# A weighted sum over a graph's edges, taken by strips of 128 receiving nodes with split fp16 products

### Which function is being tuned?

```python
dst, src = (edge_index[0], edge_index[1])     # edge_index = stack([src, dst])
messages = edge_weight[:, None] * X[src]
out = jax.ops.segment_sum(messages, dst, num_segments=X.shape[0])
```

### What was edited?

The weights' matrix is laid out anew in DRAM: 25 strips, one for each block of 128 receiving nodes. In a strip, partition p holds 27 runs of 128 cells, one run for each block of weighted rows; STRIP = 27 * 128 = 3456. `prepare` works out the new place (eleven operations in place of one), and the largest weight and the largest degree, from which `appnp` makes a scale `m.ws` for the weights and its inverse.

In `weighted_sum`, SyncE loads strip by strip into four buffers, and stores the x table behind the first. x is split once into a high and a low fp16 part (`xp`). For each strip, ScalarE writes the scaled high fp16 part of the matrix (`whi`), and VectorE the low one (`wlo`), less five of 27 blocks that GpSimd makes from strip 6 on, in two passes. There are three buffers for each part. TensorE takes each 128x128 piece of `whi`, then of `wlo`, as the stationary operand and passes the two halves of `xp`, 96 columns each. So sums stand with nodes as rows and need no turning. The norm of a group of five strips and the table's steps are issued between later strips, at lags that are written out. The small loads all go to ScalarE's queue, the edges' `dst` and `src` first and the source indices last; the squaring of the weights and the edge work come before the first strip's low part in VectorE's queue. GpSimd centres the source indices. The norms of a group reuse one small buffer.

```diff
+STRIP = MB * P
+STRIPS_IN, SPLITS = 4, 3
+BY_POOL, POOL_FROM = 5, 6
...
             do(nc.vector.tensor_tensor(dstf[:], dstf[:], away[:], ALU.add))
-            do(nc.vector.scalar_tensor_tensor(dstf[:], dstf[:], float(NP), srcf[:], ALU.mult, ALU.add))
...
+            do(nc.vector.tensor_copy(inti[:], dstf[:]))
+            do(nc.vector.tensor_scalar(dsti[:], inti[:], P - 1, None, ALU.bitwise_and))
+            do(nc.vector.tensor_scalar(inti[:], inti[:], 7, 7, ALU.logical_shift_right, ALU.logical_shift_left))
+            do(nc.vector.tensor_copy(dstf[:], inti[:]))
+            do(nc.vector.tensor_copy(away[:], dsti[:]))
+            do(nc.vector.scalar_tensor_tensor(dstf[:], away[:], float(STRIP), dstf[:], ALU.mult, ALU.add))
+            do(nc.vector.tensor_scalar(inti[:], srci[:], 7, None, ALU.logical_shift_right))
+            do(nc.vector.tensor_copy(away[:], inti[:]))
+            do(nc.vector.scalar_tensor_tensor(srcf[:], away[:], -float(P), srcf[:], ALU.mult, ALU.add))
+            do(nc.vector.tensor_tensor(dstf[:], dstf[:], srcf[:], ALU.add))
+            do(nc.vector.scalar_tensor_tensor(dstf[:], away[:], float(P * STRIP), dstf[:], ALU.mult, ALU.add))
...
+            do(nc.vector.tensor_reduce(m.emax[:, 0:1], emax[:], AX.X, ALU.max))
+            do(nc.vector.tensor_reduce(m.emax[:, 1:2], m.w[:], AX.X, ALU.max, apply_absolute_value=True))
+            do(nc.vector.tensor_reduce(m.emax[:, 2:3], m.deg[:], AX.X, ALU.max))
...
+            do(nc.vector.tensor_tensor(m.ws[:], m.alls[:, 1:2], m.alls[:, 2:3], ALU.mult))
+            scale_of(nc, do, m, m.ws[:], m.ws[:], m.wun[:])
+            do(nc.vector.tensor_scalar(m.wun[:], m.wun[:], 1.0 / XSCALE, None, ALU.mult))
...
+        mt = sb("weights", [P, STRIPS_IN, MB, P], F32)
+        whi, wlo = sb("weights_high", [P, SPLITS, MB, P], F16), sb("weights_low", [P, SPLITS, MB, P], F16)
+        xp = sb("x_parts", [P, MB, 2 * D], F16)
...
-            sp.dma_start(d.xt.rearrange("(i p) f -> p i f", p=P), m.x[:]).then_inc(xst, 16)
-            for k in range(MB):
-                if k >= R:
-                    sp.wait_ge(used, k - R + 1)
-                sp.dma_start(mt[:, k % R, :], rows[:, k, :]).then_inc(fetched[k % R], 16)
-                if k == 0:
-                    sp.dma_start(dsti[:], d.dst_s).then_inc(eld, 16)
-                    sp.dma_start(srcti[:], d.src_t.rearrange("t e -> (t e)").rearrange("(p c) -> p c", p=P)).then_inc(stl, 16)
-                if k == R + 1:
+            strips = d.mt.rearrange("(o p k c) -> p o k c", p=P, k=MB, c=P)
+            for o in range(NB):
+                if o >= STRIPS_IN:
+                    sp.wait_ge(low_v, o - STRIPS_IN + 1)
+                    if o - STRIPS_IN >= POOL_FROM:
+                        sp.wait_ge(low_g, o - STRIPS_IN - POOL_FROM + 1)
+                sp.dma_start(mt[:, o % STRIPS_IN, :, :], strips[:, o, :, :]).then_inc(fetched[o % STRIPS_IN], 16)
+                if o == 0:
+                    sp.dma_start(d.xt.rearrange("(i p) f -> p i f", p=P), m.x[:]).then_inc(xst, 16)
+                if o == 8:
                     sp.wait_ge(stm, 1)
                     sp.dma_start(d.srct.rearrange("(p c) -> p c", p=P), srct[:]).then_inc(sts, 16)
...
         def _(g):
+            do = Chain(g, gchain)
             g.wait_ge(xst, 16)
             for q in range(PARTS):
                 nc.gpsimd.indirect_dma_start(far[:, q, :], None, d.xt,
                                              bass.IndirectOffsetOnAxis(m.carried[:, q:q + 1], 0)).then_inc(farg, 16)
+            g.wait_ge(stl, 16)
+            do(nc.gpsimd.tensor_copy(srcf[:], srcti[:]))
+            nc.gpsimd.tensor_scalar(srct[:], srcf[:], -float(MID), None, ALU.add).then_inc(stm, 1)
+            g.wait_ge(stm, 1)
             g.wait_ge(farg, 16 * PARTS)
+            for o in range(POOL_FROM, NB):
+                g.wait_ge(high, o + 1)
+                g.wait_ge(summed, o - SPLITS + 1)
+                a = own(o)
+                kept = mt[:, o % STRIPS_IN, a:MB, :]
+                do(nc.gpsimd.tensor_scalar(kept, kept, m.ws[:], None, ALU.mult))
+                nc.gpsimd.tensor_tensor(wlo[:, o % SPLITS, a:MB, :], kept, whi[:, o % SPLITS, a:MB, :],
+                                        ALU.subtract).then_inc(low_g, 1)
...
+            def low_parts(g):
+                blk = blocks(g) if g < NEND else slice(NB, MB)
+                v.wait_ge(xhigh, g + 1)
+                rows = m.x[:, blk, :] if g < NEND else far[:]
+                nc.vector.scalar_tensor_tensor(xp[:, blk, D:2 * D], rows, XSCALE, xp[:, blk, 0:D], ALU.mult,
+                                               ALU.subtract).then_inc(xlow, 1)
...
+            def edge_ends():
+
+                v.wait_ge(eld, 16)
+                do(nc.vector.tensor_copy(dstf[:], dsti[:]))
+                do(nc.vector.memset(m.brk[:], 0.0))
+                do(nc.vector.tensor_tensor(m.brk[:, 1:T], dstf[:, 1:T], dstf[:, 0:T - 1], ALU.not_equal))
...
+            def square_weights():
+                v.wait_ge(wl, 144 + 32 * (LIMBS - 1))
+                pair = m.wmr[:, 0, :].rearrange("p (a f) -> p a f", f=D)
+                nc.vector.tensor_tensor(sqw[:, 0:2, :], pair, pair, ALU.mult).then_inc(squared, 1)
...
+            for g in range(NEND):
+                low_parts(g)
+            square_weights()
+            edge_ends()
+            low_parts(NEND)
+            stepped = 0
+            for o in range(NB + rows_at + 1):
+                if o < NB:
+                    v.wait_ge(high, o + 1)
+                    if o >= SPLITS:
+                        v.wait_ge(summed, o - SPLITS + 1)
+                    n = own(o)
+                    nc.vector.scalar_tensor_tensor(wlo[:, o % SPLITS, 0:n, :], mt[:, o % STRIPS_IN, 0:n, :], m.ws[:],
+                                                   whi[:, o % SPLITS, 0:n, :], ALU.mult, ALU.subtract).then_inc(low_v, 1)
+                if o == 2:
+                    bound_scales()
+                if o == 4:
+                    v.wait_ge(rooted, 1)
...
+                g = group_at(o, sums_ready)
+                if g is not None:
+                    v.wait_ge(summed, ENDS * (g + 1))
+                    nc.vector.scalar_tensor_tensor(sums[:, blocks(g), :], blocks_of(m.ps[:, g % 2, 0:ENDS * D]), m.wun[:],
+                                                   m.x[:, blocks(g), :], ALU.mult, ALU.add).then_inc(taken, 1)
                     v.wait_ge(taken, g + 1)
-                    centre(nc, do, m, sums, sq[:, blk, :], blk)
-                    variance(nc, m, blk)
-                if g >= 1:
-                    normalise(nc, v, do, m, m.x, sums, g - 1, ROOTS_SAGE + 3 * NEND)
+                    centre(nc, do, m, sums, sq[:], blocks(g))
...
+                g = group_at(o, rows_at)
+                if g is not None:
+                    normalise(nc, v, do, m, m.x, sums, g, ROOTS_SAGE + 3 * NEND)
...
 
-            a.dma_start(m.srci[:], d.src_s).then_inc(wl, 16)
...
                 a.dma_start(m.bias[:, k, :], d.bias[k].rearrange("(a f) -> a f", a=1).to_broadcast([P, D])).then_inc(wl, 16)
-            a.wait_ge(bounded, 1)
-            nc.scalar.activation(big[:], big[:], ACT.Sqrt).then_inc(rooted, 1)
-            a.wait_ge(whole, 1)
-            for q, n in CUTS[0::2]:
-                nc.scalar.activation(wide[:, q:q + n], m.ps[0:D, q // CW, 0:n], ACT.Copy).then_inc(wided, 1)
+            a.dma_start(m.srci[:], d.src_s).then_inc(wl, 16)
+            for g in range(NEND):
+                nc.scalar.activation(xp[:, blocks(g), 0:D], m.x[:, blocks(g), :], ACT.Copy, scale=XSCALE).then_inc(xhigh, 1)
+            for o in range(NB + rows_at + 1):
+                if o < NB:
+                    a.wait_ge(fetched[o % STRIPS_IN], 16 * (o // STRIPS_IN) + 16)
+                    if o >= SPLITS:
+                        a.wait_ge(highs_used, o - SPLITS + 1)
+                        a.wait_ge(low_v, o - SPLITS + 1)
+                        if o - SPLITS >= POOL_FROM:
+                            a.wait_ge(low_g, o - SPLITS - POOL_FROM + 1)
+                    nc.scalar.activation(whi[:, o % SPLITS, :, :], mt[:, o % STRIPS_IN, :, :], ACT.Copy,
+                                         scale=m.ws[:]).then_inc(high, 1)
+                if o == 0:
+                    a.wait_ge(farg, 16 * PARTS)
+                    nc.scalar.activation(xp[:, NB:MB, 0:D], far[:], ACT.Copy, scale=XSCALE).then_inc(xhigh, 1)
+                if o == 3:
...
+            def sum_strip(o, split, first, last):
+
+                out = m.ps[:, o // ENDS % 2, o % ENDS * D:(o % ENDS + 1) * D]
+                for k in range(MB):
+                    if first and o == 0:
+                        if k % ENDS == 0:
+                            pe.wait_ge(xlow, min(k // ENDS, NEND) + 1)
+                    for h in range(2):
+                        mm = nc.tensor.matmul(out, split[:, o % SPLITS, k, :], xp[:, k, h * D:(h + 1) * D],
```

(72 more changed lines are left out.)

208 lines of the change are left out of this document (92 added, 116 removed).

### What did one profiled run look like?

How to read it: one execution, slowest core, us unless ns; L and a number is a source line. 1 busy time by engine, 2 the same in 40 slices (tenths; PEclk the granted TensorE clock), 3 DMA queues, 4 the chain that set the end, 5 groups by cost and what they waited for, 6 DMA issues and landing times. The chain is left out here.

```text
span 2462.7 us, 56144 instructions
## 1 busy us (share of the span) xinstructions
PE 2054.2 (83%) x21375; PEld 1842.5 (75%) x21375; DVE 1627.3 (66%) x4661; ACT 874.7 (36%) x1203; POOL 1245.4 (51%) x973
## 2 busy tenths in 40 slices
PE   5294539999999999999978859969999969999972
PEld 4142229999999999999977724459989958899872
DVE  6897996555555555555745640077888857888877
ACT  0195530000000000000012100049999918999950
POOL 0380018777778777774000000007777764777763
PEclk9995559999999999999988879969999968999985
DMA  3397002232322223231000059524445423454531
GB/s 135 85 385 266 1 4 22 22 32 22 32 22 22 22 23 32 22 32 22 18 7 2 1 219 355 194 58 125 146 142 165 122 86 101 141 166 127 162 117 40
DMA packets 150939, 227.56 MB, mean 92 GB/s; under 512 B 87649, under 2 KB 109825, under 8 KB 147106
## 3 DMA queue, kind: packets, MB, share of 16 engines
q1 hardware_dynamic: 70994, 186.72, 21.0%
q0 software_dynamic: 74688, 28.51, 11.9%
q10 hardware_dynamic: 5008, 9.07, 1.2%
HBM read 123.37 MB, written 100.84 MB: 91 GB/s over the span
## 5 line engine op out<-in xcount | busy, mean ns | idle before, releaser
L587 PE MATMUL ps<-parts,at 128*128 128x192 f16 x11250 | 960.4, 249 | 52.1 <-DVEq L686 23.5
L587 PEld LDWEIGHTS ps<-parts,at 128*128 128x128 f16 x11250 | 947.0, 99 | 59.8 <-issue 54.3
L1379 POOL DMA_INDIRECT messages_c<-y_table,srci_sb x504 | 509.6, 1011 | 389.3 <-DMA y_table<-ytab 236.4
L628 POOL DMA_INDIRECT weight_matrix<-w,place x392 | 611.9, 1561 | 168.3 <-issue 95.6
L1588 PE MATMUL ps<-yparts,source_onehots_c 128*128 128x192 f16 x7000 | 618.0, 248 | 35.0 <-ACT picked_pairs_c L1419 24.1
L1588 PEld LDWEIGHTS ps<-yparts,source_onehots_c 128*128 128x128 f16 x7000 | 574.2, 98 | 63.0 <-ACT picked_pairs_c L1419 50.3
L707 DVE SCALAR_TENSOR_TENSOR t<-ps,coef,g 128x96 f32<-128x96 f32 x400 | 126.9, 317 | 280.0 <-PE ps L587 278.8
L1407 ACT ACTIVATE source_gaps_c<-sources_spread,unshift 128x1280 f16<-128x1280 f16 x216 | 295.0, 1366 | 19.6 <-ACT source_onehots_c L1410 10.4
L656 ACT ACTIVATE ea_limbs<-ea_in,ea_scale 128x392 f16<-128x392 f32 x32 | 19.9, 621 | 792.5 <-DMA ea_in<-in_eaT 767.3
L1410 ACT ACTIVATE source_onehots_c<-source_gaps_c 128x1280 f16<-128x1280 f16 x216 | 274.4, 1270 | 6.9
L1462 DVE TENSOR_SCALAR source_onehots_c<-sources_spread,shift 128x1280 f16<-128x1280 f16 x484 | 270.4, 568 | 0.4
(11 more groups left out here) (360 smaller groups left out, 1449.7 us busy)
## 6 DMA issues: line engine op xcount, KB each, us to landing
weight_matrix<-blank SPq DMA_DIRECT2D x27, 1600.0 KB
weights<-weight_matrix SPq DMA_DIRECT2D x27, 1600.0 KB, 10.0
run_max<-messages_c SPq DMA_DIRECT2D x28, 960.0 KB
ea_c<-edge_limbs SPq DMA_DIRECT2D x28, 896.0 KB
edge_limbs<-ea_limbs SPq DMA_DIRECT2D x128, 98.0 KB
run_max<-messages_c SPq DMA_DIRECT2D x28, 384.0 KB, 4.0
sources_spread<-sources_by_tile ACTq DMA_DIRECT2D x26, 320.0 KB, 3.3
messages_c<-y_table,srci_sb POOLq DMA_INDIRECT x504, 2.6
```

Of the source, the lines that this page charges most:

```text
L587: mm = nc.tensor.matmul(m.ps[:, bank, 0:2 * D], m.at[:, s, blk * P:(blk + 1) * P], parts[:, s, :], start=(s == 0), stop=(s == NB - 1))
L628: nc.gpsimd.indirect_dma_start(cells, bass.IndirectOffsetOnAxis(m.place[:, t:t + 1], 0), m.w[:, t:t + 1], None, compute_op=ALU.add).then_i ...
L1379: nc.gpsimd.indirect_dma_start(msg[:, k % 2, j, :], None, d.yt, bass.IndirectOffsetOnAxis(m.srci[:, k * TURN + j:k * TURN + j + 1], 0)).th ...
```

### What were the times without the change?

| What | us |
|---|---|
| runs: 2676.32, 2672.07, 2674.30; median | 2674.3 |
| profiled execution: span | 2462.7 |
| median of the runs less span | 211.6 |
| `weighted_sum`, first DMA issue to the next stage's first | 201.6 |

### What happened to the run time?

Run time went down by 1.3%.

The changed kernel takes 2637.95 us (median of 4 runs, 2633.34 to 2639.51), the kernel before 2673.19 beside it: a ratio of 0.9867, 95% interval 0.9853 to 0.9881, 35 us faster. The forecast was 2657, 17 us faster, in a range from 2640 to 2684.

The account below looks back on a forecast made before the run. TensorE's fp32 products were taken to set weighted_sum's pace. The new stage's steps, with 4 us for the clock, summed to an end at 1626.5 instead of 1643.6, 17 us earlier: 2657, range 2640 to 2684.

Parts of the forecast that it names:

- Off the path: Outside weighted_sum: prepare's added instructions (4.6 us), maxima, weights' scale and scatters taken as hidden, clearing as unchanged; cost 0.
- (a): Opening of weighted_sum: VectorE's wait for the small loads is over at 1464, bounds 1455 and 1472.
- (e): TensorE's clock in weighted_sum: 4 us allowed (0 to 12) for a granted clock below full speed.
- (d): Tail of weighted_sum: last low products, sums to variance, root, rows and the table, 16.3 us in all, to 1622.
- (b): VectorE's small work, 16 us, with six whole low halves (22.9) and the carried rows' (0.4): 39 us, to 1503.
- (c): Strips 6 to 24: VectorE's 83 us and GpSimd's passes, 1.8 us a strip, take turns: 103 us, to 1606.
- my formula of turns: Strips 6 to 24: VectorE's 83 us plus 19 times GpSimd's passes a strip, less 14 us without hindrance.
- the second rival: Strips 6 to 24: GpSimd's passes cost 2.9 us a strip, in turns with VectorE; time 2678; chance 0.24.
- The first: Strips 6 to 24: GpSimd and VectorE don't hinder each other, TensorE's 92 us set the pace; 2647; chance 0.24.
- The third: weighted_sum: TensorE is slower than its pairs in edge_conv; at half speed throughout 2750; chance 0.05.
- The fourth: Opening of weighted_sum doesn't shorten: small loads land at 1472, adding 8 us to whichever case holds; no chance of its own.
- One sign of being wrong: Wrong altogether if ScalarE waits for the strips' loads in strips 6 to 24, or VectorE for small loads past 1475.

### Why was the prediction right and wrong, step by step?

**Off the path: the step that failed.** "What the change does off the path" was costed at 0, instruction by instruction, and the instructions do cost next to nothing: appnp and sage kept their length, and so did prepare but for GpSimd's start (109.7 and 107.5 us with and without the 11 instructions, of which GpSimd's start explains 1.6). What was left out is what the edits change without an instruction of their own: the address of the blank tile (7 us in build_counts, shown by the move of 64 bytes alone) and the code that GpSimd finds loaded (6 to 7 us in prepare, shown by one instruction). "So clearing it is unchanged" was concluded from the number of cells; the clearing went from 373 to 396 GB/s. GpSimd's idle 8 us before its first fill stand in the trace of before; that the change would end them could not be read there. With these 13 to 14 us and the stage as forecast the time is 2643 to 2644, inside the range.

**The stage: 182.6 us, where 184.4 was the sum.** That it came so close is luck: (a) and (e) were 8 and 4 us too long, (d) 7 and (b) and (c) 2 each too short, and (c) had its mechanism wrong.

(a) 14.1 and not 21.9 us to the passed wait. Only two strips stood ahead of the small loads, as SyncE's issue of the second lasted until 11.4 us; the bounds (13 and 30 us) held.

(b) 40.7 us, forecast 39. The first low half came 9.3 and not 6 us behind the squares, as VectorE waited 3.3 us for the carried rows. The whole low half has the 3.8 us forecast, though its 1.04 ns a column stand in no row (rows 5 give 1.01 as a difference).

(c) 104.7 us, forecast 103, but not in the way forecast. GpSimd's passes cost 1.88 + 1.39 = 3.3 us even with no low half beside them, above the upper bound of 2.9: the fill was a poor stand-in for passes that read. By my formula of turns that is 83 + 19 x 3.3 - 14 = 132 us, and the kernel would have been slower, as the second rival says beyond 2.7 us. It was not, since only part of the passes falls on VectorE. The overlap was 83 + 63 - 105 = 41 us, not 14. The timeline shows how they share; first GpSimd, then VectorE, of the changed kernel:

```profile
1508.28 4.72 POOL L1105 TENSOR_SCALAR weights<-weights,weight_scale 128x640 f32<-128x640 f32 x1
1513.08 3.03 POOL L1106 TENSOR_TENSOR weights_low<-weights,weights_high 128x640 f16<-128x640 f32 x1
1516.09 4.71 POOL L1105 TENSOR_SCALAR weights<-weights,weight_scale 128x640 f32<-128x640 f32 x1
1520.89 1.89 POOL L1106 TENSOR_TENSOR weights_low<-weights,weights_high 128x640 f16<-128x640 f32 x1
```
```profile
1507.25 3.99 DVE L1193 SCALAR_TENSOR_TENSOR weights_low<-weights,weight_scale,weights_high 128x2816 f16<-128x2816 f32 x1 [0.21 <-DVE x_sb L188]
1511.17 3.68 DVE L1193 SCALAR_TENSOR_TENSOR weights_low<-weights,weight_scale,weights_high 128x2816 f16<-128x2816 f32 x1
1514.77 4.29 DVE L1193 SCALAR_TENSOR_TENSOR weights_low<-weights,weight_scale,weights_high 128x2816 f16<-128x2816 f32 x1
1518.98 0.70 DVE L1213 SCALAR_TENSOR_TENSOR y_sb<-ps,weight_unscale,x_sb 128x480 f32<-128x480 f32 x1
1519.72 0.65 DVE L172 TENSOR_REDUCE st<-y_sb 128x5 f32<-128x480 f32 x1
...
1521.56 1.74 DVE L175 TENSOR_TENSOR sq<-y_sb 128x480 f32<-128x480 f32 x1
```

Three low halves take 12.0 us and not 9.45: 2.5 us lost. Beside them two passes take 4.7 us in place of 1.9. The ends tell who goes first: a pass that begins beside a low half ends 1.75 us (first kind) or 1.26 us (second kind) after that low half, nearly its own length, here at 1513.00 after 1511.24 and at 1516.11 after 1514.85. So GpSimd is put off until the low half is through. A low half loses less here: at most 0.5 us beside a first pass and 1.1 beside a second. Most of the waiting is GpSimd's: VectorE's 19 low halves lost 67.9 - 59.9 = 8 us in all, while a strip's passes grew from 3.3 to 5.8 us. So GpSimd, which in the forecast only took turns on VectorE's path, became the pace: 19 x 5.8 = 110 us, from 1506.9 on without a pause. The square at 1521.56 beside a pass takes 1.74 us in place of 0.66; the operation that reads PSUM and the reduction keep their 0.70 and 0.65. The rule of the Trainium skill that the prediction weighed (page SBUF — State Buffer, section Who interferes with whom) is borne out as to which instructions hinder each other. Of VectorE's modes that use both ports, the same section of the Trainium skill says that whoever issues first holds the shared pair for the whole instruction. The traces show something like it in one direction, as GpSimd's passes end as if they had waited for the end of a low half. In the other they don't: a low half loses at most 0.5 us to a pass of 1.9 us.

(d) 23.1 us, forecast 16.3: GpSimd's last passes end 6.9 us behind VectorE's last low half (fourth stretch above), and 16.2 us follow. Not all of it is GpSimd's: without the share the stretch behind the last low half is still 18.1 us, as TensorE then has the last high half to do as well.

(e) No separate loss: the granted clock is 0.98 to 1.00 from strip 6 to GpSimd's last pass. The stretches at 0.50 and 0.80 are the opening, where TensorE waits.

**Rivals.** The first (no hindrance, 2647) fell: removing the share gains 16 us. The second named the right place, but its sum needs the turns in full. The third fell: 54 pairs last 2.46 us, 42 to 43 ns from one to the next, at granted clock 1.00. The fourth went the other way.

```profile
1576.48 2.46 PE L1279 MATMUL ps<-x_parts,weights_high 128*128 128x96 f16 x54
```

One sign of being wrong came true: ScalarE waits for the strips' loads in (c). It follows from GpSimd's pace, as SyncE may fetch a strip only once VectorE's low half and GpSimd's passes on the one four before it are done. The waits of ScalarE and of SyncE's queue there:

```profile
ACT weights_high L1251 <- DMA weights<-weight_matrix: 24.7, 12, 3.8
```
```profile
SPq L1075 <- POOL weights_low L1106: 61.6, 12, 7.4
```

Without the share ScalarE still waits 19.9 us for the loads in strips 6 to 24, but VectorE never waits for it there, so the loads don't set the pace.

### What carries over to other kernels?

A share for a second engine can cost more than it takes over when the two hinder each other: price the helper's own pass and its passes beside the other engine, set that against what it saves, and see who waits in the end. Two of the three gains here came from side effects: look at where large DMA sources start after adding a small tile, and at what code GpSimd needs first and last. When a profile's span is far from its runs, find the stage that differs before summing.

### What did the runs show of the hardware?

A source address 64 bytes further on made the clearing 6% faster, and VectorE's register loads beside it 1.1 us instead of 2.0; only this one move was tried, so which boundary counts is not separated. GpSimd's loaded code seems to outlast an execution, which moved 7 us from the start to an idle stretch. Beside VectorE's low halves, which read two tiles, GpSimd's passes end 1.3 to 1.75 us behind the low half, as if put off until its end, while the low half loses at most 0.5 to 1.1 us. Once a low half also held up a gather that GpSimd issues (4.54 against 1.1 us).
